# Two-layer-pair cross-attention on 8 cores: the multi-head probabilities are split before they are turned, and turned by transposing DMAs

## The chip, the cores and the metric

The kernel runs on all 8 NeuronCores of one Trainium2 chip. Each core takes 8 of the 64 batch elements ("streams") and works alone; the weights go to all. The metric is the device time of the slowest core, in microseconds (us). Before the change its median over 3 runs is 324.74 us (324.51 to 325.09). Engines are named as in the profile: PE (TensorE), PEld (its weight loads), DVE (VectorE), ACT (ScalarE), POOL (GpSimd), SP (the queue that issues most DMAs).

## The reference, cut to what matters

Four cross-attention layers run one after the other on x (64, 128, 128), all against the same context (64, 77, 256). Layers 0 and 2 are a grouped attention (16 query heads of width 8, 4 key heads, an RMS norm ahead). Layers 1 and 3 are a multi-head attention of 16 heads of width 64:

```python
def mha(x, ctx, mask_A, mask_B, Wq, Wk, Wv, Wo, bo, tok_A, tok_B):
    q, k, v = heads(x @ Wq), heads(ctx @ Wk), heads(ctx @ Wv)      # 16 heads of 64
    logits = einsum('bhqd,bhkd->bhqk', q, k) * 64 ** -0.5
    col_bias[:, tok_A] = -20 * (1 - mask_A); col_bias[:, tok_B] = -20 * (1 - mask_B)
    probs = softmax(logits + col_bias, axis=-1)                    # 128 queries x 77 keys a head
    out = einsum('bhqk,bhkd->bhqd', probs, v)
    return merge(out) @ Wo + bo + x
```

## The kernel before, in words

Nearly every matmul is done in float16 with both operands split into a high half (`HI`, the value rounded to 16 bits) and a low half (`LO`, the rest), in three passes: high x high, high x low, low x high. ACT writes high halves, DVE or POOL the low ones.

**Items and slots.** A core has 8 streams and two layer pairs, so there are 16 items for the grouped attention (index g) and 16 for the multi-head attention (index m). The program is a software pipeline of 18 slots, n = 0 to 17. In slot n run the grouped attention of item g = n, the front of the multi-head attention of item m = n - 1 (queries, scores, softmax, and turning the probabilities), and its back for item p = n - 2 (probabilities times values, normalising, output projection). Keys and values of the multi-head layers are made for four streams at a time and spread over the slots; `VALUES_IN` says which value halves fall into a slot (two halves in slots 1 to 4, then one in odd and two in even slots, up to 15; none in slot 16). Every engine has its own order of instructions, written out by hand in one loop over the slots, and waits on semaphores; nothing is reordered by a scheduler. Each engine runs its own list strictly in order.

**The path of the probabilities.** The 16 heads are kept in three banks of 6, 6 and 4 heads (`HEAD_BANKS`, `SB` = 3). DVE takes the maximum of each bank and subtracts it (`shift_m`, L1105) into `probs_m`, 128 queries on the partitions, 16 x 77 keys in a row, float32. ACT takes the exponential in place (`exponential_m`, L798). The weighted sum needs the keys on the partitions, so PE turns each head by a float32 transpose against an identity into PSUM (`turn_m`, L1429, 16 transposes in four groups `k` = 0 to 3, called late in the slot, between `turn_out_g` and `output_g`). ACT copies the high half out of PSUM (`turned_m`, L803). Of the four groups of an item DVE makes the low half of the first (`turned_m`, L1113; more of them in the last items); for the others ACT makes a float32 copy `t_copy` as well, and POOL makes the low half from it (`turned_low`, L570). Both halves lie in the tile `turned`, through the view `p_tm`. In the next slot PE multiplies them with the values (`weighted_m`, L1436, 48 matmuls an item, seen in the profile as `v_tile,turned`, or `v_fourth,turned` for every fourth item), behind `scores_g`, `keys_values`, `queries_g` and `keys_m`, and ahead of `pick_values`, `queries_m`, `turn_g`, `turn_out_m` and `scores_m`.

**PSUM.** All eight banks are one ring; each use of a bank waits for the reader of the use eight places earlier (`slot_uses`, `free_of`).

**SP** loads inputs and weights, copies parts of the values into the tile of the fourth stream (`move_values`, `v_fourth<-v_tile`), and stores the output. After the loads of the start it has little to do.

## Time and profile before

| | |
|---|---|
| median of 3 runs | 324.74 us |
| span of the profiled execution, slowest core | 323.2 us |
| spans of the 8 cores | 318.8 to 323.2 us |
| busy: PE, DVE, ACT, POOL | 288.0, 271.7, 245.6, 176.7 us |
| chain that ended last, by engine | DVE 44%, PE 26%, ACT 12%, issue 9%, POOL 4%, DMA 2% |
| granted clock of TensorE, slowest core | 0.968 of full speed |
| DMA | 10.39 MB in 9258 packets, mean 32 GB/s |

The profile shows one execution of 323.2 us from its first to its last instruction, on the slowest core. Its own device time is not listed beside it; the median of the timed runs is 1.5 us above the span, which is what lies around a span. "Busy" is the time in which an engine had an instruction under way. Matmul ends are modelled, and matmuls overlap, so a time for several together is more telling than the mean of one. The 16 DMA engines are busy in the first fifth of the span and almost idle afterwards.

### The profile page before, as it was taken

The page shows a single profiled execution, that of the slowest core. Times are in us where ns is not written, and L with a number is a line of the kernel's source. Part 1 is how long each engine was busy: PE and PEld are TensorE (multiplying, and loading weights), DVE is VectorE, ACT ScalarE, POOL GpSimd, SP SyncE. Part 2 cuts the span into 40 slices and gives each one's busy share as a digit, 9 for nine tenths or more (in the row PEclk, how much of TensorE's full clock was granted, in tenths as well). Part 3 has the DMA queues.
Part 4 walks back from the last instruction along what each step waited for, and adds up shares of the span by engine and source line. Part 5 has one row for each costly group of instructions (what it writes and reads, how often), then busy time and mean ns, then how long its engine had stood idle before and what let it go on. Part 6 is the DMA issues. An engine that isn't in the chain of part 4 may idle for free.

```text
span 323.2 us, 11639 instructions; the slowest of 8 cores (318.8 to 323.2 us)
## 1 busy us (share of the span) xinstructions
PE 288.0 (89%) x4488; PEld 241.6 (75%) x4488; DVE 271.7 (84%) x669; ACT 245.6 (76%) x539; POOL 176.7 (55%) x270
## 2 busy tenths in 40 slices
PE   1868769999999999969999999999999898979875
PEld 1737646877787888858787888888888778768765
DVE  5568894979989898999989898969796979878593
ACT  5678677959797979895797979698796757575852
POOL 6389295829395775547385775557372807070500
PEclk9979778999999999997999999999999999998999
DMA  5961003400000310000000000000000100000000
GB/s 105 247 187 48 2 2 130 145 2 16 5 15 2 99 50 4 2 15 2 2 16 3 15 2 2 2 25 4 11 16 0 27 2 8 5 22 2 24 2 18
DMA packets 9258, 10.39 MB, mean 32 GB/s; under 512 B 2387, under 2 KB 7617, under 8 KB 9205
## 3 DMA queue, kind: packets, MB, share of 16 engines
q1 hardware_dynamic: 9077, 9.65, 10.7%
q8 instruction: 37, 0.61, 0.8%
q14 instruction: 16, 0.13, 0.1%
q0 software_dynamic: 128, 0.00, 0.0%
HBM read 7.85 MB, written 0.52 MB: 26 GB/s over the span
## 4 chain that ended last, share of the span: by engine, by line
DVE 44%; PE 26%; ACT 12%; issue 9%; POOL 4%; DMA 2%; SPq 1%; POOLq 0%; ACTq 0%; DVEq 0%
PE ring L1266 14%; DVE p_tg L913 5%; DVE max_m L1103 5%; DVE q_m L913 5%; DVE early L913 4%; DVE probs_m L1110 4%; DVE max_g L1053 3%; DVE early L1139 3%; ACT probs_m L801 3%; DMA st_m<-in_L_xattn_Wk_dram 2%; PE ring L1394 2%; DVE k_four L913 2%; DVE probs_g L1060 2%; PE ring L1433 2%; DVE turned L913 2%
## 5 line engine op out<-in xcount | busy, mean ns | idle before, releaser
L486 POOL TENSOR_TENSOR v_tile<-v_copy,v_tile 103x512 f16<-103x512 f32 (+1 forms) x24 | 26.7, 1130 | 83.9 <-ACT v_copy L664 83.9
L801 ACT ACTIVATE probs_m<-probs_m,log_w 128x462 f32<-128x462 f32 (+1 forms) x48 | 28.9, 635 | 40.3 <-DVE probs_m L1110 40.3
L486 POOL TENSOR_TENSOR turned<-t_copy,turned 77x512 f16<-77x512 f32 x41 | 46.9, 1154 | 8.3 <-ACT t_copy L664 8.3
L1266 PE MATMUL ring<-wv_m,ctx_four 128*103 128x512 f16 (+1 forms) x144 | 37.9, 401 | 0.0
L664 ACT ACTIVATE turned<-ring 77x512 f16<-77x512 f32 x64 | 36.6, 611 | 0.0
L1266 PE MATMUL ring<-ctx_four,wk_m 128*128 128x308 f16 x192 | 31.9, 312 | 3.5 <-POOL wk_m L486 3.1
L1433 PE MATMUL ring<-ident,probs_m 128*77 128x128 f32 x256 | 30.9, 273 | 1.4 <-ACT probs_m L801 1.4
L1433 PEld LDWEIGHTS ring<-ident,probs_m 128*77 128x77 f32 x256 | 28.3, 148 | 1.8 <-issue 1.8
L1266 PEld LDWEIGHTS ring<-ctx_four,wk_m 128*128 128x128 f16 x192 | 17.9, 102 | 14.0 <-issue 3.3
L1103 DVE TENSOR_REDUCE max_m<-ring 128x6 f32<-128x462 f32 (+1 forms) x48 | 26.3, 577 | 1.9 <-PE ring L1394 1.9
L755 ACT ACTIVATE probs_g<-probs_g,log_w,rstd 128x1232 f32<-128x1232 f32 x16 | 23.3, 1458 | 5.3 <-DVE probs_g L1060 5.3
L1394 PEld LDWEIGHTS ring<-k_four,q_m 64*128 64x128 f16 x768 | 19.1, 96 | 10.9 <-issue 10.7
L1110 DVE TENSOR_TENSOR probs_m<-ring,max_m 128x462 f32<-128x462 f32 (+1 forms) x48 | 26.3, 576 | 0.0
L1266 PE MATMUL ring<-x_sm,wq_m 128*128 128x128 f16 x384 | 25.1, 224 | 1.3 <-POOL x_sm L486 1.3
L1060 DVE TENSOR_TENSOR probs_g<-ring,max_g 128x462 f32<-128x462 f32 (+1 forms) x48 | 26.2, 571 | 0.0
L1053 DVE TENSOR_REDUCE max_g<-ring 128x6 f32<-128x462 f32 (+1 forms) x48 | 26.1, 571 | 0.0
L913 DVE TENSOR_TENSOR p_tg<-ring,p_tg 128x512 f16<-128x512 f32 (+1 forms) x48 | 25.8, 593 | 0.4 <-ACT p_tg L664 0.4
L664 ACT ACTIVATE t_copy<-ring 77x512 f32<-77x512 f32 x41 | 25.5, 623 | 0.3 <-POOL turned L486 0.3
L1266 PEld LDWEIGHTS ring<-wv_m,ctx_four 128*103 128x103 f16 (+1 forms) x144 | 16.9, 131 | 11.0 <-issue 1.5
L1266 PE MATMUL ring<-v_tile,turned 77*128 77x65 f16 x576 | 21.4, 193 | 3.8 <-POOL turned L486 2.7
L913 DVE TENSOR_TENSOR q_m<-ring,q_m 128x512 f16<-128x512 f32 x32 | 21.3, 687 | 4.0 <-ACT q_m L664 3.9
L1394 PE MATMUL ring<-k_four,q_m 64*128 64x77 f16 x768 | 23.3, 200 | 1.1 <-DVE q_m L913 1.0
(162 smaller groups left out, 765.8 us busy)
## 6 DMA issues: line engine op xcount, KB each, us to landing
st_m<-in_L_xattn_Wk_dram SPq DMA_DIRECT2D x4, 512.0 KB, 5.3
st_m<-in_L_xattn_Wv_dram SPq DMA_DIRECT2D x4, 512.0 KB, 4.9
st_m<-in_L_xattn_Wq_dram SPq DMA_DIRECT2D x2, 512.0 KB, 6.8
st_m<-in_L_xattn_Wo_dram SPq DMA_DIRECT2D x2, 512.0 KB, 8.5
v_fourth<-v_tile SPq DMA_DIRECT2D x8, 105.6 KB
out_dram<-x_nat SPq DMA_DIRECT2D x8, 64.0 KB, 2.1
v_fourth<-v_tile SPq DMA_DIRECT2D x4, 101.6 KB
early<-in_ctx_dram SPq DMA_DIRECT2D x2, 154.0 KB
```

Of the source, the lines that this page charges most:

```text
L486: return pool.tensor_tensor(out, in_, hi, ALU.subtract)
L664: return act.activation(out, in_, ACT.Copy, scale=scale)
L755: act.activation(probs_g[:, 0:HS], probs_g[:, 0:HS], ACT.Exp, bias=log_w[:, :], scale=rstd[:, g % 2:g % 2 + 1]).then_inc(sems["pg_exp"], 1)
L801: act.activation(probs_m[:, h0:h1, :], probs_m[:, h0:h1, :], ACT.Exp, bias=log_w[:, :], scale=MHA_SCALE).then_inc(sems["pm_exp"], 1)
L913: return dve.tensor_tensor(out, in_, hi, ALU.subtract)
L1053: dve.tensor_reduce(max_g[:, h0:h1], scores_view(bank("sg", g, k), k), AX_X, ALU.max).then_inc(sems["sg_max"], 1)
L1060: dve.tensor_tensor(probs_g[:, h0 * S:h1 * S].rearrange("p (h s) -> p h s", s=S), scores_view(bank("sg", g, k), k), max_g[:, h0:h1].unsque ...
L1103: dve.tensor_reduce(max_m[:, h0:h1], scores_view(bank("sm", m, k), k), AX_X, ALU.max).then_inc(sems["sm_max"], 1)
L1110: dve.tensor_tensor(probs_m[:, h0:h1, :], scores_view(bank("sm", m, k), k), max_m[:, h0:h1].unsqueeze(2).to_broadcast([P, h1 - h0, S]), AL ...
L1266: ins = pe.matmul(out, a(x), b(y), start=(i == 0), stop=(i == len(passes) - 1))
L1394: return pe.matmul(ring[:, bank("sm", m, k), col:col + S], q_m[rows, x, c, :], k_four[kq % 2][rows, y, c, i, :], start=False, stop=stop)
L1433: ins = pe.transpose(ring[0:S, b, (h - h0) * T:(h - h0 + 1) * T], probs_m[:, h, :], ident[:, :])
```

## The change

The probabilities of an item are split into high and low halves where they are, with the queries on the partitions. ACT runs the exponential twice for each bank: once with a float16 output into a new tile `p_parts` (that is the high half), once with the float32 output in place. POOL subtracts one from the other and writes the low half. `p_parts` has 128 places a head and half, of which 77 are used; the rest is set to zero once. Then SP issues one transposing DMA for each bank, from `p_parts` to `turned`: 12, 12 and 8 blocks of 128 x 128 float16. PE waits for the landing of a bank ahead of the bank's weighted sum. PE's transposes, the copies out of PSUM, the low halves of DVE, and the four PSUM uses an item are gone. The diff, cut to its core:

```diff
-        p_tm = turned[0:S, :].bitcast(F16).rearrange("p (a h t) -> p a h t", a=2, t=T)
+        p_tm = turned[:, :].bitcast(F16).rearrange("p (h a t) -> p h a t", a=2, t=T)
-        t_copy = [sb(f"t_copy{n}", [S, BANK], F32) for n in range(2)]
+        p_parts = sb("p_parts", [P, H, 2, P], F16)
+        turned_m = [ctx.enter_context(nc.semaphore(f"turned_m{k}")) for k in range(SB)]
...
+            def turn_m(m, k):                                       # SP
+                h0, h1 = HEAD_BANKS[k]
+                sp.wait_ge(sems["pm_low"], SB * m + k + 1)
+                if m:
+                    sp.nop(nofuse=True)
+                    sp.wait_ge(sems["om_raw"], SB * (m - 1) + k + 1)
+                sp.dma_start_transpose(p_tm[:, h0:h1].rearrange("p h a t -> p (h a) t"),
+                                       p_parts[:, h0:h1].rearrange("p h a s -> p (h a s)")).then_inc(turned_m[k], 16)
...
             for n in range(SLOTS):                                  # SP, ahead of move_values and store
+                m, p = n - LAG, n - LAG - 1
+                if 0 <= m < ITEMS:
+                    for k in range(SB):
+                        turn_m(m, k)
...
-            def turned_low(m, k):                                   # POOL, k in the groups that are not DVE's
-                rest(p_tm[:, LO, hs, :], t_copy[u % 2][:, :]..., p_tm[:, HI, hs, :]).then_inc(sems["tm_low"], 1)
+            def probs_low_m(m, k):
+                pool.wait_ge(sems["pm_hi"], SB * m + k + 1)
+                pool.wait_ge(sems["pm_exp"], SB * m + k + 1)
+                rest(p_parts[:, h0:h1, LO, 0:S], probs_m[:, h0:h1, :], p_parts[:, h0:h1, HI, 0:S]).then_inc(sems["pm_low"], 1)
...
+                pool.memset(p_parts[:, :, :, S:], 0.0)              # once, in value_ones
...
             def exponential_m(m, k):                                # ACT
                 act.wait_ge(sems["sm_sub"], SB * m + k + 1)
+                if m:
+                    act.wait_ge(turned_m[k], 16 * m)
+                act.activation(p_parts[:, h0:h1, HI, 0:S], probs_m[:, h0:h1, :], ACT.Exp, bias=log_w[:, :],
+                               scale=MHA_SCALE).then_inc(sems["pm_hi"], 1)
                 act.activation(probs_m[:, h0:h1, :], probs_m[:, h0:h1, :], ACT.Exp, bias=log_w[:, :], scale=MHA_SCALE)...
...
             def shift_m(m, k):                                      # DVE
-                if m and k == 0:
-                    dve.wait_ge(sems["tm_raw"], MT * m)
+                if m:
+                    dve.wait_ge(sems["pm_low"], SB * (m - 1) + k + 1)
...
             def weighted_m(m, k):                                   # PE
-                pe.wait_ge(sems["tm_lo"], dve_turned(m, last + 1))
-                if last >= dve_turns(m):
-                    pe.wait_ge(sems["tm_low"], pool_turned(m, last + 1))
+                pe.wait_ge(turned_m[k], 16 * (m + 1))
```

**ACT.** In the order of ACT, this is the end of slot 10, from the exponentials on, before the change (`turned` and `t_copy` are the copies of the turned probabilities, `v_tile` and `v_copy` those of a value half):

```order
L801 ACTIVATE probs_m<-probs_m,log_w 128x462 [waits sm_sub] x2
L801 ACTIVATE probs_m<-probs_m,log_w 128x308 [waits sm_sub]
L664 ACTIVATE v_tile<-ring 103x8x64 [waits v_moved,om_raw,v_raw]
L664 ACTIVATE v_copy<-ring 103x512 [waits v_lo]
L664 ACTIVATE v_tile<-ring 103x8x64 [waits v_moved,om_raw,v_raw]
L664 ACTIVATE v_copy<-ring 103x512 [waits v_lo]
L664 ACTIVATE x_nat<-ring 128x128 [waits ym_raw]
L664 ACTIVATE o_tg<-ring 128x128 [waits yg_raw,ot_raw]
L664 ACTIVATE turned<-ring 77x512 [waits om_raw,tm_raw] x3
L664 ACTIVATE t_copy<-ring 77x512 [waits tm_low]
L664 ACTIVATE turned<-ring 77x512 [waits om_raw,tm_raw]
L664 ACTIVATE t_copy<-ring 77x512 [waits tm_low]
```

and this is the same place afterwards:

```order
L799 ACTIVATE p_parts<-probs_m,log_w 128x6x77 [waits turned_m0,sm_sub]
L801 ACTIVATE probs_m<-probs_m,log_w 128x462
L799 ACTIVATE p_parts<-probs_m,log_w 128x6x77 [waits turned_m1,sm_sub]
L801 ACTIVATE probs_m<-probs_m,log_w 128x462
L799 ACTIVATE p_parts<-probs_m,log_w 128x4x77 [waits turned_m2,sm_sub]
L801 ACTIVATE probs_m<-probs_m,log_w 128x308
L660 ACTIVATE v_tile<-ring 103x8x64 [waits v_moved,om_raw,v_raw]
L660 ACTIVATE v_copy<-ring 103x512 [waits v_lo]
L660 ACTIVATE v_tile<-ring 103x8x64 [waits v_moved,om_raw,v_raw]
L660 ACTIVATE v_copy<-ring 103x512 [waits v_lo]
L660 ACTIVATE x_nat<-ring 128x128 [waits ym_raw]
L660 ACTIVATE o_tg<-ring 128x128 [waits yg_raw,ot_raw]
```

The copies of a slot's values now stand behind six exponentials instead of three, and nothing stands behind `o_tg` any more.

**POOL.** Its order around the end of a slot with one value half, before (`turned<-t_copy` is a low half of turned probabilities):

```order
L560 TENSOR_TENSOR v_packed<-v_all,piece_mask 128x450 [waits og_raw,vp_copy]
L486 TENSOR_TENSOR v_tile<-v_copy,v_tile 102x8x64 [waits v_hi,v_copied]
L486 TENSOR_TENSOR turned<-t_copy,turned 77x512 [waits tm_hi,tm_copied]
L544 TENSOR_TENSOR rstd<-ms,minus_half 128x1 [waits ms]
L486 TENSOR_TENSOR turned<-t_copy,turned 77x512 [waits tm_hi,tm_copied] x2
L486 TENSOR_TENSOR x_sm<-x_f,x_sm 128x128 [waits xm_hi]
```

and afterwards:

```order
L557 TENSOR_TENSOR v_packed<-v_all,piece_mask 128x450 [waits og_raw,vp_copy]
L483 TENSOR_TENSOR v_tile<-v_copy,v_tile 102x8x64 [waits v_hi,v_copied]
L483 TENSOR_TENSOR p_parts<-probs_m,p_parts 128x6x77 [waits pm_exp,pm_hi] x2
L483 TENSOR_TENSOR p_parts<-probs_m,p_parts 128x4x77 [waits pm_exp,pm_hi]
L541 TENSOR_TENSOR rstd<-ms,minus_half 128x1 [waits ms]
L483 TENSOR_TENSOR x_sm<-x_f,x_sm 128x128 [waits xm_hi]
```

The three low halves of the probabilities stand behind those of the slot's values, as the low halves of the turned probabilities did.

**PE.** Around the end of a slot PE's order before was this (`ident,o_ng` is `turn_out_g`, `ident,probs_m` are the transposes of the probabilities, `o_tg,wo_g` is `output_g`):

```order
L1473 MATMUL ring<-early,wo_m 128x128 x11
L1352 MATMUL ring<-ident,o_ng 128x128 [waits og_norm,to_lo]
L1433 MATMUL ring<-ident,probs_m 77x128 [waits pm_exp,to_lo]
L1433 MATMUL ring<-ident,probs_m 77x128 x3
L1433 MATMUL ring<-ident,probs_m 77x128 [waits pm_exp,sm_sub]
L1433 MATMUL ring<-ident,probs_m 77x128 x3
L1433 MATMUL ring<-ident,probs_m 77x128 [waits pm_exp,sm_sub]
L1433 MATMUL ring<-ident,probs_m 77x128 x3
L1433 MATMUL ring<-ident,probs_m 77x128 [waits pm_exp,sm_sub]
L1433 MATMUL ring<-ident,probs_m 77x128 x3
L1266 MATMUL ring<-o_tg,wo_g 128x128 [waits ot_lo,gqa_lo,v_copied]
```

and this is what stands there afterwards, up to the next slot's first matmuls:

```order
L1437 MATMUL ring<-early,wo_m 128x128 x11
L1326 MATMUL ring<-ident,o_ng 128x128 [waits og_norm,to_lo]
L1240 MATMUL ring<-o_tg,wo_g 128x128 [waits ot_lo,gqa_lo,to_lo]
L1240 MATMUL ring<-o_tg,wo_g 128x128 x2
L1295 MATMUL ring<-ones_h,x_sp 128x1 [waits q_mix,sq,kb,sm_sub]
```

The 16 transposes between `turn_out_g` and `output_g` are gone. The weighted sum of the next slot keeps its place behind the keys; its three banks wait for one landing each.

## Rows read from the trace of the kernel before

**Rows 1.** The page's head: span, busy time of each engine, share, instructions.
```profile
span 323.2 us, 11639 instructions; the slowest of 8 cores (318.8 to 323.2 us)
PE 288.0 (89%) x4488; PEld 241.6 (75%) x4488; DVE 271.7 (84%) x669; ACT 245.6 (76%) x539; POOL 176.7 (55%) x270
```

**Rows 2.** Slot 10 by stretches: length, then each engine's busy time, granted clock, DMA.
```profile
197.80:214.60 16.80, 16.74 (x278) 14.02 (x276) 14.40 (x35) 13.47 (x32) 8.95 (x15) 1.00 0.01 2
```

**Rows 3.** DVE's first instruction of each slot: duration ns, first and last start.
```profile
L1048 DVE TENSOR_SCALAR ms<-ring x16: 141/144/158, 18.1 to 286.1; 128x1 f32<-128x1 f32 x16
```

**Rows 4.** Groups by line and shape: busy us, mean ns of one, idle before.
```profile
L1433 PE MATMUL ring<-ident,probs_m 128*77 128x128 f32 x256 | 30.9, 273 | 1.4 <-ACT probs_m L801 1.4
L664 ACT ACTIVATE turned<-ring 77x512 f16<-77x512 f32 x64 | 36.6, 611 | 0.0
L664 ACT ACTIVATE t_copy<-ring 77x512 f32<-77x512 f32 x41 | 25.5, 623 | 0.3 <-POOL turned L486 0.3
L801 ACT ACTIVATE probs_m<-probs_m,log_w 128x462 f32<-128x462 f32 x32 | 21.8, 683 | 40.3 <-DVE probs_m L1110 40.3
L801 ACT ACTIVATE probs_m<-probs_m,log_w 128x308 f32<-128x308 f32 x16 | 8.6, 538 | 0.0
L913 DVE TENSOR_TENSOR turned<-ring,turned 77x512 f16<-77x512 f32 x23 | 15.1, 682 | 2.5 <-ACT turned L664 2.5
L486 POOL TENSOR_TENSOR turned<-t_copy,turned 77x512 f16<-77x512 f32 x41 | 46.9, 1154 | 8.3 <-ACT t_copy L664 8.3
L552 POOL TENSOR_TENSOR k_bd<-k_mix,group_mask 128x308 f16<-128x308 f16 x16 | 12.1, 758 | 1.0 <-DVE v_gqa L913 0.8
```

**Rows 5.** PE in order of time, slot 10: start, length, what. The weighted sum.
```profile
201.21 1.84 PE L1266 MATMUL ring<-v_tile,turned 77*128 77x65 f16 x48
```

**Rows 6.** ACT in order of time, end of slot 10: exponentials, then values.
```profile
210.40 0.68 ACT L801 ACTIVATE probs_m<-probs_m,log_w 128x462 f32<-128x462 f32 x1 [2.88 <-DVE probs_m L1110]
211.34 1.12 ACT L801 ACTIVATE probs_m<-probs_m,log_w 128x462 f32<-128x462 f32 x2 [0.25 <-DVE probs_m L1110]
212.37 0.58 ACT L664 ACTIVATE v_tile<-ring 103x512 f16<-103x512 f32 x1
212.84 0.58 ACT L664 ACTIVATE v_copy<-ring 103x512 f32<-103x512 f32 x1
```

**Rows 7.** POOL in order of time, end of slot 10: values' low half.
```profile
213.51 1.12 POOL L486 TENSOR_TENSOR v_tile<-v_copy,v_tile 103x512 f16<-103x512 f32 x1 [7.15 <-ACT v_copy L664]
```

**Rows 8.** DMA issues: KB each, median us from issue to landing.
```profile
out_dram<-x_nat SPq DMA_DIRECT2D x8, 64.0 KB, 2.1
```

**Rows 9.** DMA traffic between 24.5 and 25.5 us: packets, queue's share of 16 engines.
```profile
DMA packets 945, 0.23 MB, mean 229 GB/s; under 512 B 707, under 2 KB 934, under 8 KB 944
q1 hardware_dynamic: 944, 0.22, 101.9%
```

**Rows 10.** The same between 112.3 and 113.8 us.
```profile
DMA packets 817, 0.51 MB, mean 338 GB/s; under 512 B 16, under 2 KB 790, under 8 KB 817
q1 hardware_dynamic: 817, 0.51, 105.8%
```

**Rows 11.** PE and ACT in order of time: first weighted sum, then the last two items.
```profile
58.57 1.65 PE L1266 MATMUL ring<-v_tile,turned 77*128 77x65 f16 x48
...
306.41 0.53 PE L1266 MATMUL ring<-v_tile,turned 77*128 77x65 f16 x12 [0.21 <-POOL turned L486]
...
310.27 1.79 ACT L801 ACTIVATE probs_m<-probs_m,log_w 128x462 f32<-128x462 f32 x3
...
314.00 1.72 PE L1266 MATMUL ring<-v_fourth,turned 77*128 77x65 f16 x48 [0.74 <-DVE turned L913]
```

**Rows 12.** Stretch 20.5 to 24 us (columns as rows 2), and PE's keys around it.
```profile
20.50:24.00 3.50, 3.50 (x18) 2.05 (x17) 1.67 (x5) 2.83 (x3) 3.00 (x9) 0.58 0.65 231
...
19.41 5.01 PE L1266 MATMUL ring<-ctx_four,wk_m 128*128 128x308 f16 x24 [3.07 <-POOL wk_m L486]
...
25.75 3.38 PE L1266 MATMUL ring<-ctx_four,wk_m 128*128 128x308 f16 x24
```

More of the change, by code:

```diff
@@ L69, in build @@
     G_TURNS = [(b, min(BLOCKS, b + TURN)) for b in range(0, BLOCKS, TURN)]
[L70 to L83 removed]
+    GT, OT = len(G_TURNS), NOC // TURN
     SS_COL = HEADS_B * S
@@ L161, in slot_uses @@
             uses += [("mq", m, k) for k in range(2)] + [("om", p, b) for b in range(SB)] + [("sm", m, b) for b in range(SB)]
-            return uses + [("to", p, k) for k in range(OT)] + [("tm", m, k) for k in range(MT)]
+            return uses + [("to", p, k) for k in range(OT)]
         if 0 <= p < ITEMS:
@@ L185, in slot_uses @@
         uses += [("ct", st, 0) for st in CT_IN_SLOT.get(n, ())]
-        if 0 <= m < ITEMS:
-            uses += [("tm", m, k) for k in range(MT)]
         if 0 <= g < ITEMS:
@@ L651, in _ @@
                 if 0 <= m < ITEMS:
-                    for k in range(dve_turns(m), MT):
-                        if m == ITEMS - 2 and k == dve_turns(m):
-                            x_low_m(m + 1)
-                        turned_low(m, k)
-                        if k == dve_turns(m) and g + 1 < ITEMS:
-                            inverse_norm(g + 1)
-                elif g + 1 < ITEMS:
+                    for k in range(SB):
+                        probs_low_m(m, k)
+                    if m == ITEMS - 2:
+                        x_low_m(m + 1)
+                if g + 1 < ITEMS:
                     inverse_norm(g + 1)
@@ L859, in _ @@
                         exponential_m(m, k)
-                    for k in range(MT):
-                        turned_m(m, k)
                     last_layer(p)
@@ L900, in _ @@
                     spread_hits()
-                if 0 <= m < ITEMS:
-                    for k in range(MT):
-                        if m == ITEMS - 2 and k == dve_turns(m):
-                            x_high_m(m + 1)
-                        turned_m(m, k)
+                if m == ITEMS - 2:
+                    x_high_m(m + 1)
         @block.vector
@@ L1202, in _ @@
                         turned_out_m(p, k)
-                    for k in range(MT):
-                        turned_m(m, k)
                     continue
@@ L1251, in _ @@
                     finish_g(g)
-                if 0 <= m < ITEMS:
-                    for k in range(dve_turns(m)):
-                        turned_m(m, k)
                 if g < ITEMS - 1:
@@ L1427, in rest_of_scores_m @@
                 ins.then_inc(sems["sm_raw"], 1)
-            def turn_m(m, k):
-                b, h0 = bank_for("tm", m, k), k * TURN
-                pe.wait_ge(sems["pm_exp"], SB * m + bank_of_head(h0 + TURN - 1) + 1)
-                for h in range(h0, h0 + TURN):
-                    ins = pe.transpose(ring[0:S, b, (h - h0) * T:(h - h0 + 1) * T], probs_m[:, h, :], ident[:, :])
-                ins.then_inc(sems["tm_raw"], 1)
             def weighted_m(m, k):
@@ L1504, in _ @@
                         turn_out_m(p, k)
-                    for k in range(MT):
-                        turn_m(m, k)
                     continue
@@ L1541, in _ @@
                     turn_inputs(st)
-                if 0 <= m < ITEMS:
-                    for k in range(MT):
-                        turn_m(m, k)
                 if g < ITEMS:
```

41 lines of the change are left out of this document (6 added, 35 removed).

## The prediction

> **What bounds the kernel now.** I read the page's head first: PE is busy 89% of the span and DVE 84% [rows 1], so neither alone is the bound. A window over one slot shows more: in the 16.80 us of slot 10 PE is busy 16.74 us, at full clock, DVE 14.40, ACT 13.47, POOL 8.95, and DMA moves almost nothing [rows 2]. The slots start 17.87 us apart on average, (286.1 - 18.1) / 15 [rows 3]. Then I read one slot in order of time. The weighted sum of the last item runs on PE from 201.21 to 203.05 [rows 5], the first exponential of the current one starts at 210.40 [rows 6]: 7.35 us, filled with queries, transposes, scores and DVE's copies. From that exponential to the next slot's weighted sum (about 201.21 + 17.87 = 219.1) there are 8.7 us, filled with other work of PE and DVE. That gap is the cover under which the probabilities can be turned. The change lives or dies by it.
>
> **What is removed and added.** PE loses 256 transposes, 30.9 us busy, 1.93 a slot. ACT loses 36.6 + 25.5 = 62.1 and gains 48 exponentials, 21.8 + 8.6 = 30.4. DVE loses 15.1. POOL loses 46.9 and gains 32 low halves of 462 columns and 16 of 308. Between 308 columns (758 ns) and 512 (1154 ns) 462 come to 1.06 us, so 34 + 12 = 46: nothing won [rows 4]. If all other work were the bound, DVE's 15.1 and PE's 30.9 would be the gain. They count only if the turned probabilities still land in time.
>
> **The new chain.** I count from the start of the first exponential of an item.
> 1. ACT now runs six exponentials instead of three. Two of them, 462 and 308 wide, take 1.03 to the next instruction (211.34 to 212.37 [rows 6]), so six take about 3.0. Then come the value copies, 0.47 apart: the first `v_copy` is done at 3.0 + 0.5 + 0.6 = 4.1.
> 2. POOL makes the values' low halves first, 1.12 each [rows 7]: with two halves to 6.3, with one to 5.2. Only then comes the first low half of the probabilities, 1.06: done at 7.35, or 6.25 with one value half. The other two follow in 1.0 and 0.7 and are hidden behind the first DMA.
> 3. SP issues the DMAs. None shows in the old trace. The fixed part I take from the 64 KB store, 2.1 us to landing [rows 8], less 0.2 for its bytes: 1.9. For the transfer: an item has 32 blocks of 128 x 128 float16, 1.05 MB, 51 of 128 columns of them padding. It reads as 4096 pieces of 256 bytes. Small packets cost 16 engines x 1.0 us x 1.019 / 944 = 17.3 ns each in a stretch of mostly under 512 B [rows 9], and 16 x 1.5 x 1.058 / 817 = 31 ns in one of mostly 512 B [rows 10]. Pieces of 256 bytes lie between; I take the middle, 24 ns: 4096 x 24 / 16 = 6.2 us an item. Lower end: bytes at the best long rate, 1.05 MB at 338 GB/s [rows 10], 3.1 us. Upper end: the turned rows land as 32-byte pieces (16 source rows at a time), 32,768 x 17.3 / 16 = 35 us. I stay at 6.2, as the reads are like packets that were seen, and the 32-byte writes are not.
> 4. PE's weighted sum keeps one bank of 12 matmuls behind the last landing: 48 took 1.84 [rows 5], so 12 with their tail about 0.6.
>
> Together 7.35 + 1.9 + 6.2 + 0.6 = 16.05 against a cover of 8.7 + 1.8. The weighted sum ends that much behind the exponential, and the next exponential comes 7.35 after it, since `queries_m`, `turn_g` and `scores_m` stand behind the weighted sum in PE's order and DVE's copies behind those. So a slot takes 23.4 us with two value halves, 22.3 with one. It is a chain through all items, not a throughput: the savings above lie beside it and are worth nothing.
>
> On the transfer the Trainium skill ("DMA: Bandwidth & Descriptors", section "Latency and other measured facts") gives a transposing DMA 261 GB/s. By that an item takes 4.0 us instead of 6.2, and the sum falls by 16 x 2.2 = 35 us to an estimate of 397. No row of before can test it.
>
> **The sum.** The first weighted sum ends at 60.2, the last at 315.7, the span 7.5 later [rows 11]. The first is late by 5.5 (23.4 - 17.87). Slots 2 to 15 carry it from item 0 to item 14, eight with two value halves and six with one: 8 x 23.4 + 6 x 22.3 = 321.0. The last item has no values in its slot: from the weighted sum's end (306.94) to the exponential (310.27) 3.3, then 0.55 + 0.68 + 1.06 = 2.3 to the first low half, 1.9 + 6.2 + 0.6: 14.3. Then 60.2 + 5.5 + 321.0 + 14.3 + 7.5 = 408.5.
> The clock comes on top. After a wait of 3.07 us and a stretch with little PE work, PE ran at a granted 0.58 between 20.5 and 24 us, so mostly at 1.2 instead of 2.4 GHz, and 24 matmuls took 5.01 us that took 3.38 at full clock [rows 12]. PE will now wait some 7 us in each slot ahead of and between the banks. What follows the last landing and feeds DVE (a bank, `pick_values`, half of `queries_m`, 1.4 us at full clock) then takes twice that: 1.4 x 16 = 22. Behind it DVE's own copies are the slower side.
> Span 408.5 + 22 = 430.5. The median stands 1.5 above the span of before: **432 us**.
>
> **Edits that cost nothing.** The one `memset` of the padding stands on POOL ahead of its long wait for the first weights. DVE's new wait for `pm_low` of the item before and ACT's for the landing before are over a slot earlier. SP's `v_fourth` copies and stores now queue behind three transposes; the copies are needed a slot later, the stores end last only in item 15, where no transposes follow. With the transposes gone PE waits for `o_tg` ahead of `output_g`, some 0.7 a slot; it lies within the new wait.
>
> **The rivals.**
> - *B, the transfer is fast.* At 3.1 us an item 16 x 3.1 = 50 us are given back: 382, and 360 if PE then waits so little that the clock stays up. For it: the queue is idle [rows 2], and large copies did reach 338 GB/s [rows 10]. Against it: small pieces never did so here; 229 GB/s was their best [rows 9].
> - *C, the write side decides.* At 35 us an item: 432 + 16 x 28.8 = 893 us. Half way down, 15 us, it is 573. Against it: no ordinary packet seen was split that small. The Trainium skill ("VectorE: DVE Perf Modes", section "The three transpose paths") gives one 128 x 128 block 1309 ns by DMA against 390 on TensorE. Were the 32 blocks taken one after another, an item would need 41.9 us and the kernel an estimate of about 1000; no row here bears on whether they overlap.
> - *D, the clock stays low.* If PE stays at 1.2 GHz through all it does from the landing to the scores (203.15 to about 207.8 in slot 10, 4.65 us), the chain grows by 4.7 a slot instead of 1.4: 432 + 16 x 3.3 = 485.
> - *E, faster.* All lands within the cover, and DVE's 15.1 us are the gain: 323.2 - 15.1 + 1.5 = 310. It decides where the first bank lands before PE comes to it, 8.7 us behind the exponential. POOL alone is done only at 7.35 there (6.25), which leaves 1.4 to 2.5 us for issue, 1.9 us fixed part and the first bank's transfer. With two value halves even a free transfer is late, so it needs a fixed part well under any seen.
> - That the change doesn't do what it says I leave out: the order shows 48 transposing DMAs, and no transpose by PE of `probs_m`.
>
> **Chances.** The forecast (6.2 us an item, give or take 2: 400 to 465) 0.40; B 0.25; D, or a transfer of up to 12 us, 0.17; C and all above 580 0.15; E 0.02; the rest about as before 0.01. A measurement of this kernel can tell 0.2% from no change; that gives faster 0.02, same 0.01, slower 0.97. The range: from 363 (B with most of the clock term gone) to 580 (C half way). It leaves out the far part of C and the fast edge of B, 2 in 10. The likeliest case's own range is 400 to 465.
>
> **What would show it.** Right: PE idle ahead of `v_tile,turned`, ended by the DMA, 5 us and more a slot; the transposes issued one behind another right after POOL's `p_parts`; a slot of 22 to 25 us; the granted clock down once a slot; the three landings of an item spread over 4 to 6 us. Wrong: landings before PE comes (E), all three within 3 us of POOL's last write (B), or 10 us apart (C). The steps 1 and 2 are wrong if POOL's first `p_parts` doesn't end 6 to 7.5 us behind the first exponential.

## The result, and the profile after

The changed kernel takes 421.91 us (median of 4 runs, 421.60 to 422.42) against 324.73 us for the kernel before (4 runs, 324.51 to 325.09). The ratio is 1.300, 95% interval 1.298 to 1.302: 97 us slower. Forecast were 432 us. Some executions fall into a slower state of the chip, in which a die shows a lower granted clock; times and ratios in this document are those of the other executions, and their number is given.

The page of the profiled execution, the lines that answer to [rows 1] and the kinds of DMA issues:

```profile
span 420.1 us, 11065 instructions; the slowest of 8 cores (408.6 to 420.1 us)
PE 312.7 (74%) x4232; PEld 261.0 (62%) x4232; DVE 262.4 (62%) x646; ACT 228.0 (54%) x482; POOL 175.4 (42%) x278
...
DMA packets 76328, 27.14 MB, mean 65 GB/s; under 512 B 69459, under 2 KB 74689, under 8 KB 76277
...
DMA 23%; PE 21%; DVE 16%; ACT 14%; issue 13%; SPq 7%; POOL 6%; POOLq 0%; ACTq 0%; DVEq 0%
...
turned<-p_parts SPq DMA_TRANSPOSE x48, 3.9
...
out_dram<-x_nat SPq DMA_DIRECT2D x8, 64.0 KB, 2.1
```

Every engine but PE has less to do than before, and each is busy for a smaller share: DVE fell from 84 to 62%, ACT from 76 to 54%. DMA, which was next to nothing in a slot before [rows 2], now has the largest share of the chain that ends last. PE is the odd one. It runs 256 instructions fewer and is busy 24.7 us longer on the slowest core (17 in the mean of the eight), so the same matmuls take more time.

The waits of the slowest core (us in total, times, longest), then three groups of instructions (shortest, median and longest duration in ns, first and last start in us):

```profile
PE ring L1240 <- DMA turned<-p_parts: 45.4, 37, 7.1
PE ring L1240 <- DVE o_tg L897: 40.5, 16, 2.9
DVE o_tg L897 <- ACT o_tg L660: 34.9, 15, 3.5
...
L1032 DVE TENSOR_SCALAR ms<-ring x16: 146/158/159, 17.2 to 365.4; 128x1 f32<-128x1 f32 x16
L431 SPq DMA_TRANSPOSE turned<-p_parts x48: 1231/1606/2459, 55.6 to 406.2; - x48
L608 POOL MEMSET p_parts<- x1: 1606/1606/1606, 8.0 to 8.0; 128x1632 f16 x1
```

PE has two large waits that it did not have: for the landing, and for `o_tg` ahead of `output_g`, which DVE gets late because ScalarE is late. SP issues the first DMA of an item within 0.1 us of POOL's first low half; the weighted sum of the item before, whose buffer the DMA overwrites, was over by then (at 233.8 for the issue at 247.66 shown below). The slots start (365.4 - 17.2) / 15 = 23.21 us apart; it was 17.87 [rows 3]. The last two lines also show what one issue costs on SP, 1.6 us, and the memset, 1.6 us on POOL at 8.0 us, ahead of its first long wait.

One slot in order of time (start, length, what; the idle time before in brackets), the end of slot 9 and slot 10, then the windows over slot 10 (busy time of PE, PEld, DVE, ACT, POOL; granted clock; DMA share; GB/s):

```profile
241.14 0.68 ACT L799 ACTIVATE p_parts<-probs_m,log_w 128x462 f16<-128x462 f32 x1 [1.95 <-DVE probs_m L1094]
244.80 0.58 ACT L660 ACTIVATE v_copy<-ring 103x512 f32<-103x512 f32 x1
245.28 0.26 ACT L660 ACTIVATE o_tg<-ring 128x128 f16<-128x128 f32 x1
245.46 1.12 POOL L483 TENSOR_TENSOR v_tile<-v_copy,v_tile 103x512 f16<-103x512 f32 x1 [4.06 <-ACT v_copy L660]
246.01 0.48 PE L1240 MATMUL ring<-o_tg,wo_g 128*128 128x128 f16 x3 [2.65 <-DVE o_tg L897]
246.54 2.73 POOL L483 TENSOR_TENSOR p_parts<-probs_m,p_parts 128x462 f16<-128x462 f32 x3
247.66 5.09 SPq L431 DMA_TRANSPOSE turned<-p_parts  x3
252.16 0.71 PE L1240 MATMUL ring<-v_tile,turned 77*128 77x65 f16 x18
255.26 1.81 PE L1240 MATMUL ring<-v_tile,turned 77*128 77x65 f16 x30 [2.39 <-DMA turned<-p_parts]
257.28 2.72 PE L1240 MATMUL ring<-x_sm,wq_m 128*128 128x128 f16 x24
266.26 0.68 ACT L799 ACTIVATE p_parts<-probs_m,log_w 128x462 f16<-128x462 f32 x1 [2.55 <-DVE probs_m L1094]
...
240.00:246.00 6.00, 2.92 (x63) 2.54 (x63) 3.36 (x10) 4.40 (x9) 1.94 (x2) 0.92 0.00 0
246.00:252.20 6.20, 6.19 (x48) 4.80 (x49) 4.85 (x12) 1.86 (x6) 5.81 (x10) 0.53 0.58 110
252.20:255.30 3.10, 0.71 (x21) 0.61 (x20) 0.58 (x2) 1.73 (x2) 0.86 (x3) 0.99 1.20 112
255.30:257.10 1.80, 1.80 (x36) 1.80 (x37) 0.64 (x2) 0.00 (x0) 0.00 (x0) 0.50 0.11 22
257.10:263.00 5.90, 5.90 (x54) 5.73 (x51) 3.65 (x8) 3.58 (x7) 0.94 (x1) 0.58 0.01 3
263.00:270.00 7.00, 7.00 (x122) 5.19 (x121) 5.10 (x12) 4.45 (x10) 0.00 (x0) 1.00 0.00 0
```

Read it from the top. Exponentials, value copy, POOL's low half of the values, POOL's first low half of the probabilities, SP, landings, weighted sum, queries, and 25.1 us after the first exponential the next one. The second wait stands in the same picture: ScalarE copies `o_tg` only behind six exponentials and the value copies, and PE stands 2.65 us for it at 246.01. In the windows PE works at a granted 0.50 to 0.58 through three of six stretches, so mostly at 1.2 instead of 2.4 GHz, after it stood idle for half of the first and for 2.4 us of the third.

DMA traffic around one landing:

```profile
DMA packets 4193, 1.07 MB, mean 107 GB/s; under 512 B 4192, under 2 KB 4192, under 8 KB 4192
q1 hardware_dynamic: 4192, 1.05, 74.2%
```

An item goes as 4096 packets of 256 bytes, with 96 of 4 bytes beside them. In 10 us the queue used 74.2% of 16 engines, on 4192 packets: 16 x 10 x 0.742 / 4192 = 28 ns each, in a slot where they were slow. Over the whole span the queue's share rose from 10.7% of 323.2 us to 30.3% of 420.1 us for 67,072 packets more: 16 x (127.3 - 34.6) / 67,072 = 22 ns each. From its first packet to its last an item took 5.2 to 5.6 us in 14 of the 16 items, 6.3 and 6.7 us in the other two; the slot shown is the slowest.

### The profile page after: what moved, and what is told of

It is laid out like the page before. It is cut to its first block, busy times and chain, and to the rows that moved or that the text cites. A ratio compares the mean times of both kernels' runs of the same rounds, so it can differ in the third digit from the quotient of the medians.

```text
span 420.1 us, 11065 instructions; the slowest of 8 cores (408.6 to 420.1 us)
## 1 busy us (share of the span) xinstructions
PE 312.7 (74%) x4232; PEld 261.0 (62%) x4232; DVE 262.4 (62%) x646; ACT 228.0 (54%) x482; POOL 175.4 (42%) x278
## 3 DMA queue, kind: packets, MB, share of 16 engines
q1 hardware_dynamic: 76149, 26.44, 30.3%
## 4 chain that ended last, share of the span: by engine, by line
DMA 23%; PE 21%; DVE 16%; ACT 14%; issue 13%; SPq 7%; POOL 6%; POOLq 0%; ACTq 0%; DVEq 0%
DMA turned<-p_parts 20%; PE ring L1240 13%; ACT probs_m L801 5%; SPq L431 4%; POOL p_parts L483 4%; PE ring L1307 4%; DVE max_m L1087 4%; DVE p_tg L897 4%; DVE early L897 3%; ACT p_parts L799 3%; DMA st_m<-in_L_xattn_Wo_dram 3%; DVE probs_m L1094 2%; DVE q_m L897 2%; ACT v_tile L660 2%; POOL v_tile L483 1%
## 5 line engine op out<-in xcount | busy, mean ns | idle before, releaser
L483 POOL TENSOR_TENSOR p_parts<-probs_m,p_parts 128x462 f16<-128x462 f32 (+1 forms) x48 | 43.7, 940 | 10.1 <-ACT probs_m L801 10.0
L799 ACT ACTIVATE p_parts<-probs_m,log_w 128x462 f16<-128x462 f32 (+1 forms) x48 | 30.2, 630 | 32.5 <-DVE probs_m L1094 32.5
L1240 PEld LDWEIGHTS ring<-v_tile,turned 77*128 77x128 f16 x576 | 25.2, 111 | 35.4 <-issue 35.2
L1104 DVE RECIPROCAL den_m<-ring 128x6 f32<-128x6 f32 (+1 forms) x48 | 9.1, 190 | 50.3 <-PE ring L1240 49.8
L1240 PE MATMUL ring<-x_sm,wq_m 128*128 128x128 f16 x384 | 37.2, 281 | 3.3 <-POOL x_sm L483 3.3
L1240 PE MATMUL ring<-o_tg,wo_g 128*128 128x128 f16 x48 | 6.2, 248 | 40.5 <-DVE o_tg L897 40.5
L1240 PEld LDWEIGHTS ring<-x_sm,wq_m 128*128 128x128 f16 x384 | 33.8, 131 | 3.4 <-issue 3.4
L557 POOL TENSOR_TENSOR v_packed<-v_all,piece_mask 128x450 f16<-128x450 f16 x16 | 15.3, 957 | 49.2 <-ACT v_all L660 49.2
L660 ACT ACTIVATE q_m<-ring 128x512 f16<-128x512 f32 x32 | 19.0, 599 | 23.9 <-PE ring L1240 23.2
L1307 PE MATMUL ring<-ident,probs_g 128*128 128x128 f32 x160 | 29.6, 354 | 1.7 <-ACT probs_g L751 1.7
L1307 PEld LDWEIGHTS ring<-ident,probs_g 128*128 128x128 f32 x160 | 26.1, 192 | 1.9 <-issue 1.9
```

The lines of the kernel that those rows point to most:

```text
L483: return pool.tensor_tensor(out, in_, hi, ALU.subtract)
L557: pool.tensor_tensor(v_packed[g % 2][:, :, :, :].rearrange("p n a d -> p n (a d)"), v_all[:, :, :], piece_mask[:, :].unsqueeze(2).to_broad ...
L660: return act.activation(out, in_, ACT.Copy, scale=scale)
L799: act.activation(p_parts[:, h0:h1, HI, 0:S], probs_m[:, h0:h1, :], ACT.Exp, bias=log_w[:, :], scale=MHA_SCALE).then_inc(sems["pm_hi"], 1)
L1104: dve.reciprocal(den_m[:, h0:h1].unsqueeze(2), outputs_view(m, k)[:, :, MD:MD + 1]).then_inc(sems["om_rcp"], 1)
L1240: ins = pe.matmul(out, a(x), b(y), start=(i == 0), stop=(i == len(passes) - 1))
```

## The experiments

The theory: a slot is a closed chain (exponential, value copies, POOL, SP, landing, weighted sum, queries, scores, exponential). A second, shorter one runs through `o_tg` and becomes the bound when the first is shortened; it joined the theory after experiments 1 to 4. Rivals: the bytes or the kind of DMA set the time wherever the chain runs; the low clock does; each wait of PE is paid on its own.

**1. Next to no transfer.** From item 1 on each DMA is a plain copy of one head's high half, so most of the turned probabilities is left out.

```
+                if m:
+                    sp.dma_start(p_tm[:, h0, 0, :], p_parts[:, h0, 0, :]).then_inc(turned_m[k], 16)
+                    return
                 sp.dma_start_transpose(...)
```

> From the second item on each of an item's three DMAs moves 256 bytes a row instead of its blocks, and turns nothing; every wait, the exponentials and the low halves stay. Chain theory: the landing falls from 7.35 + 1.9 + 5.3 us behind an item's first exponential to POOL's last low half plus 2.1, about 11.2 us, so some 3.4 us an item: 421.9 - 50 = 372 us, and with less waiting the clock comes back in part, down to 350. Rival, the fixed part of a DMA decides and not its bytes: less than 20 us are won, 402 or more.

Measured 365.41 us (2 runs, 363.93 and 366.89), ratio 1.126 (1.120 to 1.131), between the chain theory's value of 372 and the 350 that it allowed for the clock. The landing took 1.7 us, SP's issue 0.47. PE's wait for the landing fell to 14.1, and its wait for `o_tg` stayed:

```profile
PE ring L1243 <- DVE o_tg L900: 43.7, 16, 2.9
PE ring L1243 <- DMA turned<-p_parts: 14.1, 12, 4.9
```

So issue and transfer, with the clock that comes back, carry 56.5 of the 97 us. With a transfer that is nearly free the kernel is still 41 us slower than before.

**2. Half the blocks.** Each DMA turns the first half of its heads; the rest is left out.

```
+                if m:
+                    h1 = (h0 + h1) // 2
```

> From the second item on only the first half of each bank's blocks is turned (6, 6 and 4 instead of 12, 12 and 8). If the 5.3 us of an item scale with its blocks, 2.6 us an item go: 421.9 - 42 = 380 us. If they are the three DMAs' own fixed parts (1.6 us of SP's queue each), they stay, and it is above 410.

Measured 388.91 us (2 runs), ratio 1.198 (1.196 to 1.200), 9 us above the value expected. SP's issue fell from 1.61 to 1.23 us and the landing from 3.9 to 2.8. Half the blocks save 33 us, and dropping nearly all the rest another 23.5. Size counts, with a fixed part beside it, and the trace shows where it lies: the three issues start 1.3 us apart, and from its first packet to its last an item takes about 3.5 us where the whole one took 5.3. The expectation had 2.65 off the transfer; it was 1.85.

**3. POOL's order.** The low halves of the probabilities go ahead of those of the values. Nothing is left out.

```
+                if 0 <= m < ITEMS:
+                    for k in range(SB):
+                        probs_low_m(m, k)
                 for t, k in VALUES_IN[n]:
                     values_low(t, k)
...
-                if 0 <= m < ITEMS:
-                    for k in range(SB):
-                        probs_low_m(m, k)
```

> POOL makes the three low halves of the probabilities ahead of the low halves of the values; nothing else changes. By the chain the first low half is then done 2.3 us behind the first exponential instead of 7.35 (two value halves) or 6.25 (one): 8 x 5.0 + 6 x 4.0 = 64 us less, 358; the landings then come about when PE gets there, so the clock stays up and it may reach 340. Rival: the transfer is the bound whatever it starts behind, so that an earlier start only moves the wait: above 400.

Measured 363.75 us (4 runs, 362.18 to 364.70), ratio 1.120 (1.117 to 1.123), 6 us above the value. Moving one loop gives back 58 us, as much as making the transfer tiny, and the transfer is the same as before (median landing 3.8). The head and PE's two waits:

```profile
PE 283.8 (78%) x4232; PEld 235.5 (65%) x4232; DVE 264.3 (73%) x646; ACT 225.2 (62%) x482; POOL 179.1 (50%) x278
...
PE ring L1240 <- DVE o_tg L897: 46.3, 16, 5.5
PE ring L1240 <- DMA turned<-p_parts: 8.9, 4, 7.0
```

The landing now comes in time but for four waits. With the wait for it went 29 us of PE's *busy* time for the same 4232 matmuls. The chain can be read piece by piece, means of items 1 to 14 in the two traces: from an item's first exponential to SP's first issue 7.24 us before the edit and 2.52 after it, from there to the weighted sum's end 8.00 and 9.55, from there to the next exponential 8.59 and 7.50. That is 4.26 a slot, 60 us in 14 slots; the last piece, 1.1 a slot, is PE at the higher clock: granted 1.00 in 13 of the 14, where the changed kernel had it in 3.

**4. PE kept at work.** Twelve, ten and four idle matmuls where PE stood, to hold the clock up.

```
+                keep_busy(b, 12)
                 pe.wait_ge(sems["ot_lo"], g + 1)
...
+                if k:
+                    keep_busy(b, 10 if k == 1 else 4)
                 pe.wait_ge(turned_m[k], 16 * (m + 1))
```

> PE runs idle matmuls of 512 columns in its three waits of a slot (12 ahead of output_g, 10 and 4 ahead of the second and third bank), into the bank that is written next. Only the granted clock should change. Clock theory: it rises from 0.82-0.85 to above 0.95 and the 22 us of the prediction's clock term come back: about 400 us. Rival: the slowed matmuls lie beside DVE's copies, and the time stays within 5 us of 422 or rises by the added matmuls.

Measured 478.58 us in a single run, 57 us slower than the changed kernel; with one run no ratio is given. The granted clock, in the mean of a core, was 0.81 to 0.87 in that run, against 0.81 to 0.86 in the changed kernel. The profile is of another execution, of 485.92 us; in it the added matmuls ran mostly at the low clock themselves (granted 0.60 in this stretch):

```profile
277.37 3.76 PE L1330 MATMUL ring<-picks 77*128 77x512 f16 x10
```

Ten take 3.76 us, 0.38 each, and end at 281.1, when the second bank had landed at 280.3; the four ahead of the third bank took another 1.9 us from 281.9, when that bank had landed at 281.2. So they stood in front of work that could have begun. PE was busy 417.4 us in this kernel. The edit did not raise the clock, so it does not tell what the clock costs.

**5. The same bytes, not turned.** Three plain copies of a constant tile, with the same waits, queue and sizes; the turning is left out.

```
-                sp.dma_start_transpose(p_tm[:, h0:h1].rearrange("p h a t -> p (h a) t"), p_parts...)
+                sp.dma_start(p_tm[:, h0:h1].rearrange("p h a t -> p (h a t)"), ones_src[:, 0:width])
```

> Same waits, queue and bytes as the changed kernel (three DMAs an item, 4096 elements a partition in all), but each copies a constant tile of ones straight instead of turning the probabilities; the output is not the reference's. It separates the price of turning from the price of moving 1 MB. In the changed kernel SP spends 1.6 us on each of the three issues and the last one lands 3.9 us after its issue, with pieces of 256 bytes. Theory 'the turning costs it': a plain copy has far longer pieces, so each DMA lands in about 2.5 us and SP's issue falls under 0.5 us; that shortens the chain of a slot by 1.1 (the first and second issue no longer stand one behind the other past the last half's readiness) plus 1.4 (landing), 2.5 us, 16 x 2.5 = 40 us: 382 (375 to 392). Rival 'moving the bytes costs it, however they are laid out': landing stays near 3.9 us and the time within 1% of 421.9. What is left above the kernel before then belongs to the chain through POOL's low halves, not to the kind of DMA.

Measured 376.18 us (2 runs, 375.00 to 377.36), ratio 1.158 (1.154 to 1.162). A transposing DMA costs 46 us more than a plain copy of the same bytes, 6 more than the value expected. The page and the issues:

```profile
DMA packets 16168, 27.14 MB, mean 73 GB/s; under 512 B 3155, under 2 KB 8385, under 8 KB 16117
...
turned<-ones_src SPq DMA_DIRECT2D x32, 384.0 KB, 2.7
...
L433 SPq DMA_DIRECT2D turned<-ones_src x48: 464/465/599, 55.7 to 360.0; - x48
```

The bytes are the same to the hundredth of a megabyte, in 60,000 packets fewer. SP issues one in 0.47 us instead of 1.61, and it lands in 2.7 instead of 3.9. The two kinds differ in the issue, in the size of the packets and in the turning, and no run parts the three: a plain copy in pieces of 256 bytes was not tried.

**6. `o_tg` ahead of the values on ScalarE.**

```
+                if g < ITEMS:
+                    turned_out_g(g)
                 for t, k in VALUES_IN[n]:
                     values_m(t, k)
...
-                if g < ITEMS:
-                    turned_out_g(g)
```

> The changed kernel with one edit: ScalarE copies the turned shared output (o_tg) ahead of the copies of the values instead of behind them. In the trace of the changed kernel PE stands 2.5 us a slot before output_g for the o_tg chain (40.5 us in all, the second longest wait of PE). Chain theory: that wait is not on the chain that sets the slot, because the same PE stands again a few us later for the DMA's landing, which is set by ScalarE's exponentials and value copies and POOL's low halves; o_tg in front of the value copies even delays POOL's v_tile by the 0.5 us of its copy. So the o_tg wait falls from 40 to under 15 us, the wait for the DMA grows by as much (from 45 to about 70), and the time is within 10 us of 421.9: 425 (415 to 432). Rival 'each wait of PE is paid on its own': 40 us go and the time is 382 to 390.

Measured 429.81 us (2 runs, 428.76 and 430.85), ratio 1.324. PE's waits:

```profile
PE ring L1240 <- DMA turned<-p_parts: 70.5, 35, 7.0
...
PE ring L1240 <- DVE o_tg L897: 20.8, 16, 2.1
```

The wait for `o_tg` fell by 19.7 us and the one for the landing rose by 25.1. The value copies, POOL's low halves and the transfers all start later. PE's 40 us for `o_tg` were not on the chain of the changed kernel, and taking half of them off made it 8 us slower. I had expected 3 (up to 10), so this is inside the range. The spans of the two profiled executions differ by 6.8 us: 2.6 lie ahead of the end of item 0's weighted sum, 2.4 in the next 14 items, and 1.9 between item 14's weighted sum and item 15's first exponential.

**7. Both orders.** Experiments 3 and 6 together.

> o_tg first on ScalarE and the low halves of the probabilities ahead of the values' on POOL together. With the probabilities first (363.75 us alone) the landing is seldom waited for (8.9 us) and the o_tg wait is 46.3 us, so now that one is on the chain. Chain theory: moving o_tg ahead takes most of it off: 363.8 - 16 x 1.5 to 16 x 2.5 = 324 to 340, 335 as the value. It gains here though the same edit alone gains nothing. Rival 'both edits are independent': it moves this kernel by what it moves the changed one, by nothing if that one stays at 422.

Measured 357.12 us (3 runs, 356.43 to 357.17), ratio 1.099 (1.096 to 1.101): 6.6 us better than with POOL's order alone, where I had expected 29. The sign turned, as the theory has it (the same edit costs 8 us in 6 and gains 6.6 here). The size was wrong, and the waits show where the rest went:

```profile
PE ring L1240 <- DVE o_tg L897: 24.9, 16, 5.5
PE ring L1240 <- DMA turned<-p_parts: 22.5, 19, 7.0
```

21.4 us of the wait for `o_tg` went, and 13.6 came back as a wait for the landing, which had been close behind.

**8. The weighted sum a slot later, with both orders.** A second buffer for the turned probabilities; weighted sum, normalisation and output projection of an item run one slot later; SP issues the value copies ahead of the transposing DMAs. The short last slot becomes two ordinary ones.

```
-    SLOTS = ITEMS + LAG + 1
+    SLOTS = ITEMS + LAG + 2
-                g, m, p = n, n - LAG, n - LAG - 1
+                g, m, p = n, n - LAG, n - LAG - 2
-                    sp.wait_ge(sems["om_raw"], SB * (m - 1) + k + 1)
+                    sp.wait_ge(sems["om_raw"], SB * (m - 2) + k + 1)
```

> As the kernel with both orders, and the weighted sum, its normalisation and its output projection run one slot later than now, with a second buffer for the turned probabilities, so that the landing has a whole slot of time; SP issues the copies of the values ahead of the transposing DMAs. One slot more at the end (17 in place of the short last one). Chain theory: the DMA's landing is waited for nowhere, the o_tg wait is short, PE has 192 transposes and their evictions fewer than before: between 308 and 325, value 317, which would beat both kernels. Rival A 'the clock sets it': PE still stands in every slot and drops to the lower clock for 6 to 10 us of each, so 330 to 350. Rival B 'SP is the bound': 5 us of issue a slot hold up the other DMAs behind it: a wait of ScalarE or PE for a DMA over 2 us a slot appears.

Measured 325.39 us (10 runs, 323.12 to 326.70) beside 324.55 for the kernel before, ratio 1.002 (0.9995 to 1.004). No difference can be told, and 317 was too hopeful; the time lies just above its range of 308 to 325. The rivals, 330 and more by the clock, or 2 us of waiting for a DMA in each slot, did not come either.

```profile
PE 267.1 (82%) x4232; PEld 220.4 (68%) x4232; DVE 262.8 (81%) x646; ACT 224.1 (69%) x482; POOL 178.4 (55%) x278
...
PE ring L1207 <- DVE o_tg L882: 25.1, 16, 5.5
PE ring L1207 <- DMA turned_b<-p_parts: 1.5, 3, 0.7
PE ring L1207 <- DMA turned<-p_parts: 0.9, 3, 0.6
...
L1017 DVE TENSOR_SCALAR ms<-ring x16: 150/159/160, 18.3 to 282.5; 128x1 f32<-128x1 f32 x16
```

The landing is waited for 2.4 us in the whole kernel. The slots start (282.5 - 18.3) / 15 = 17.61 us apart, 0.26 less than before; 15 of them save 3.8 us. From the last of these marks to the end there are 41.5 us where it was 37.1 [rows 1, 3]: the added slot takes 4.4 back.

**9. The weighted sum a slot later, alone.** Experiment 8 with POOL's and ScalarE's orders as in the changed kernel.

> The weighted sum one slot later, with its second buffer and SP's values ahead of the transposing DMAs, but POOL's values ahead of the probabilities' low halves and ScalarE's o_tg behind the value copies, as in the changed kernel. It parts the 96 us that the three edits gave together (421.9 to 325.6). Chain theory: with a whole slot for the landing neither POOL's nor SP's place in the order matters, so no wait of PE for the DMA over 5 us in all; what stays is o_tg behind the exponentials and, in the slots with values, behind two to four value copies of 0.6 us (about 14 x 1.2 us over the slots): 325.6 + 14 to 20 us, value 341 (335 to 350). Rival 'POOL's order was still holding something': PE waits for the landing by more than 15 us and the time is above 350. Rival 'the o_tg place is worth what it was with the early weighted sum' (363.8 to 357.1, 6.6 us): 332.

Measured 354.09 us (4 runs, 353.80 to 355.20), ratio 1.092 (1.089 to 1.095), above the range expected. PE's waits are as the chain theory said (1.7 us for the DMA, 43.7 for `o_tg`), so the rival of POOL's order holding up the landing is out. What I had left out is in the head:

```profile
PE 279.0 (79%) x4232; PEld 231.7 (66%) x4232; DVE 258.3 (73%) x646; ACT 225.1 (64%) x482; POOL 174.8 (50%) x278
```

Against experiment 8 PE waits 18.6 us longer for `o_tg` and needs 11.9 us more for the same matmuls. Together 30.5, for a difference of 28.7.

**10. `o_tg` between the exponentials.** In experiment 8 the copy is moved ahead of the last two exponentials.

```
-                    for k in range(SB):
+                    for k in range(SB - 1):
                         exponential_m(m, k)
                 if g < ITEMS:
                     turned_out_g(g)
+                if 0 <= m < ITEMS:
+                    exponential_m(m, SB - 1)
```

> The kernel with the later weighted sum and both orders, and ScalarE's o_tg copy moved from behind the six exponentials to in front of the last two. In its trace the chain runs each slot through DVE's probs_m, ScalarE's exponentials, o_tg, PE's output_g and the next slot, and o_tg stood 0.1 to 0.9 us behind its own transpose because of the exponentials (four slots: 0.9, 0.4, 0.1, 0.9). The exponentials themselves are waited for only by a DMA that has a slot to spare. Chain theory: 15 slots by about 0.55 us, 8 us off 325.6: 318 (313 to 323), which would be faster than both kernels. Rival 'PE's own order sets the slot now, the wait is replaced by the next one (DVE's second half of o_tg, the value copies)': 325.6 within 1.5 us.

Measured 328.79 us (5 runs, 328.44 to 330.13), ratio 1.015 (1.012 to 1.018): 3.4 us slower than experiment 8, outside both expectations.

```profile
PE ring L1209 <- DVE o_tg L884: 19.1, 16, 5.5
PE ring L1209 <- ACT v_copy L654: 5.9, 11, 0.7
...
PE ring L1268 <- ACT v_copy L654: 3.5, 6, 0.6
```

The wait for `o_tg` lost 6.0 us. By the waits another took its place: PE's next work needs banks that ScalarE frees with the value copies, and those now came after two more exponentials, 9.4 us of waits against 3.3.

**All of them by PE's account.** PE's busy time, its two waits and the time, each from the kernel's own page and waits. The instructions on PE are the same 4232 in every row.

| kernel | time, us | PE busy | wait for landing | wait for `o_tg` |
|---|---|---|---|---|
| 6, `o_tg` first | 429.8 | 306.4 | 70.5 | 20.8 |
| changed kernel | 421.9 | 312.7 | 45.4 | 40.5 |
| 2, half the blocks | 388.9 | 293.8 | 28.1 | 42.1 |
| 5, plain copies | 376.2 | 291.9 | 17.5 | 42.3 |
| 1, tiny copies | 365.4 | 285.9 | 14.1 | 43.7 |
| 3, POOL's order | 363.8 | 283.8 | 8.9 | 46.3 |
| 7, both orders | 357.1 | 283.2 | 22.5 | 24.9 |
| 9, later alone | 354.1 | 279.0 | 1.7 | 43.7 |
| 8, later, both orders | 325.4 | 267.1 | 2.4 | 25.1 |

Read down the column of PE's busy time from the changed kernel on: where PE waits less in sum, the same matmuls get shorter. Each row is one core, the slowest, and cores of one execution differ: in the changed kernel PE is busy 298 to 313 us, and the row has the highest. The mean of the eight cores is 307.4 us in experiment 6, 303.7 in the changed kernel and 265.0 in experiment 8; between the last two that is 39 us of a 93 us longer mean span.

## Why the prediction was right, and where it was off

The mechanism was the one forecast. The cover under which the transposes used to lie is shorter than the new chain, PE waits in every slot, and what the other engines save lies beside the chain. The sizes of its terms were off in both directions, and the errors partly cancel. Term by term, with the trace of the changed kernel:

- *First exponential to first low half*, 7.35 us with two value halves and 6.25 with one. It is the time to SP's issue: 247.66 - 241.14 = 6.5 with one; in the next two slots, read in the same view, 7.6 with two and 6.5 with one. 0.25 short: six exponentials take 3.2 us and not 3.0. Over items 1 to 14 this adds 5.0 us, as items 1 and 5 took 8.5 and 8.1.
- *Issue, transfer and the last bank*, 1.9 + 6.2 + 0.6 = 8.7. From SP's issue to the weighted sum's end it is 7.7 us for item 0, 7.5 for the item after the one shown, 7.9 for the last; 9.4 in the slot shown, whose packets were slow, and 8.0 in the mean of items 1 to 14: 9.8 us less than forecast, the largest error. The price of 24 ns a packet between two rows [rows 9, 10] was a little high against 22 ns. The issue on SP, 1.6 us three times, has no term in the sum; it runs beside the transfer, which is as slow. The rate in the Trainium skill ("DMA: Bandwidth & Descriptors", section "Latency and other measured facts"), 261 GB/s for a transposing DMA with a non-contiguous middle dimension and about 350 to 400 for a contiguous one, is above what the trace shows: 1.05 MB in 5.3 us, 198 GB/s. The estimate of 397 made from it would have been the poorer forecast.
- *Weighted sum's end to the next exponential*, 7.35 us and 1.4 more for the low clock. The slot shown has 266.26 - 257.07 = 9.2, the next one 7.3 (281.39 to 288.73):

```profile
257.07:266.26 9.19, 9.19 (x112) 7.85 (x109) 6.93 (x15) 4.30 (x8) 0.94 (x1) 0.73 0.01 2
281.38:288.73 7.35, 7.35 (x142) 6.10 (x137) 6.71 (x14) 3.98 (x9) 0.94 (x1) 1.00 0.02 5
```

  The columns are those of the windows above. The same stretch behind each weighted sum of items 0 to 13 took 7.3 us three times, at a granted clock of 1.00, and 8.2 to 9.4 eleven times, at 0.71 to 0.89, with PE busy all through. Together that is 17.5 us above 14 x 7.34, where the clock term had 1.4 x 14 = 19.6. Rival D, 4.7 us a slot, is out.
- *The sum.* Forecast were 430.5 us of span, found are 420.1. From the first weighted sum's end (63.3) to item 14's (396.9) it took 333.6 us, where 321.0 and 14 shares of the clock's 1.4, 340.6, were forecast: 7 of the 10 us. The start was 2.4 better. Two of the clock's 16 shares, 2.8 us, lie outside this stretch. The tail behind the last weighted sum cost 9.4 us instead of 7.5, again at a low clock (0.72).
- *The signs.* A slot of 23.2 us, and POOL's first low half 6.4 to 7.5 us behind the exponential in most slots (8.5 at the most) came as forecast. PE's wait for the landing did not: 45.4 / 16 = 2.8 us a slot against "5 us and more", and some 7 in the working. The rest of what was expected there stood ahead of `output_g`, 2.5 a slot. The landings of an item were spread over about 3.1 us in most slots (4.5 in the one shown), not over 4 to 6.
- *Edits that cost nothing.* The memset is hidden: the first slot starts at 17.2 us, before at 18.1 [rows 3]. The wait for `o_tg` was mis-sized, 0.7 us a slot against 2.5. I had not moved ScalarE's copy in thought behind the three exponentials that are new. It lay within the new wait, as the text has it (experiment 6), so the forecast did not suffer. It decided what every later mend was worth.
- *The rivals.* B, a fast transfer at 382 us, is what experiments 1 and 5 make of it: 365 and 376 us, with the transfer the kernel doesn't have. C is out: an item takes 5.3 us and not 35. The 1309 ns a block by DMA of the Trainium skill ("VectorE: DVE Perf Modes", section "The three transpose paths") do not add up here, 32 blocks in 5.3 us are 0.17 us each, so they overlap. E needs the landing before PE comes to it. In the changed kernel it never had a chance; POOL's order (3) gives most of it, and still 39 us stay, since behind it the `o_tg` chain was waiting.

What stays open is a part of the clock's price. Between weighted sum and exponential it is 17.5 us, read from the trace of the changed kernel; the same 14 stretches take 15.4 us less in experiment 3 (104.9 against 120.3), at 1.00 in all but the last. PE's matmuls are longer elsewhere in the slot too, and which part of those lies on the chain no run tells apart, as the one that was to hold the clock up did not.

## What to carry to other kernels

A transposing DMA off the engines is only as cheap as its landing is early: measure the cover from the moment its input is complete to the moment its output is read, and count what stands ahead of the input on every queue. In this kernel the place of one loop on POOL was worth 58 us, a transposing DMA instead of a plain one 46. When a removed step had covered a wait, look for the next chain behind it before mending: the same move of one ScalarE copy cost 8 us in one kernel and gained 7 in another, by which chain was the longer, and moved further still it cost 3.

## What the runs showed of the hardware

- SP needs 1.61 us (median) to issue a transposing DMA of six or four heads (384 or 256 KB), against 0.47 for a plain copy of the same bytes, and 1.23 with half the heads. By the first and the last of these some 0.85 us of an issue don't depend on its size (an estimate: 1.23 less the 0.38 that the other half adds).
- A transposing DMA between two places in SBUF shows as packets of 256 bytes, 22 ns each, and about 198 GB/s over 16 engines. With half the blocks in a DMA the issues set the pace, 1.3 us apart, and an item took 3.5 us instead of 5.3 from first packet to last (experiment 2). The same bytes copied straight moved at 373 to 393 GB/s in the half-microsecond slices in the middle of a transfer (experiment 5).
- PE's granted clock was 0.50 to 0.58 in stretches behind waits of 2.4 to 2.7 us (slot 10). In three of fourteen slots it was 1.00 all the way from the weighted sum to the next exponential, though PE had stood in them as well. Twenty-six more matmuls a slot did not raise it (experiment 4).
